# Attention with its recomputed key pairs scored late, and a patch embedding whose weights are centred before they are used

### What is the reference?

```python
h = conv_general_dilated(x, pe_w, (4, 4), 'VALID') + pe_b      # 4 images, 56x56 tokens, 64 channels
t = _layernorm(h.reshape(B, C, H * W).transpose(0, 2, 1), pe_ng, pe_nb)
...
h = _layernorm(x, ln1_g, ln1_b)                                # attention over an image's 3136 tokens
q, k, v = jnp.split(h @ qkv_w + qkv_b, 3, axis=-1)
rel_idx = coords[None, :] - coords[:, None] + (N - 1)
attn = jnp.einsum('bnc,bmc->bnm', q, k) + bias_table[rel_idx]  # table of 1023 entries, index clamped
attn = jax.nn.softmax(attn, axis=-1) * scale
out = jnp.einsum('bnm,bmc->bnc', attn, v)
```

### What does the change do?

In the embedding, the weights and the bias are centred over channels once, a one-row matmul adds the bias, ScalarE squares straight from PSUM, VectorE applies gain and scale, and GpSimd keeps the power and the offset; the loop becomes straight-line code, and loads not needed there are waited for at its end. In attention, the recomputed items 10 and 11 are scored after items 0 to 9 instead of among them, each weighted sum but that of item 11 moves one group earlier, the ring has 16 slots, and the key pairs that need a bias move from items 0, 2, 4, 6 to items 4, 5, 6, 8.

```diff
@@ patch embedding: GpSimd @@
+                    def inverse_deviation(n):
+                        e.wait_ge(on["squares_summed"].sem, on["squares_summed"].at(n + 1))
+                        e.tensor_tensor(moment[:, n % 2, 1], moment[:, n % 2, 0], neghalf[:], ALU.pow).then_inc(on["rstd_ready"].sem, 1)
+
+                    inverse_deviation(0)
+                    for n in range(G):
+                        if n + 1 < G:
+                            inverse_deviation(n + 1)
                         e.wait_ge(on["normalised"].sem, on["normalised"].at(n + 1))
-                        e.tensor_tensor(gained[:], normed[:, p], row("peg"), ALU.mult).then_inc(on["gain_applied"].sem, 1)
-                        e.wait_ge(on["gain_applied"].sem, on["gain_applied"].at(n + 1))
-                        e.tensor_tensor(group(p, w), gained[:], row("pen"), ALU.add).then_inc(on["embedded"].sem, 1)
-                        e.wait_ge(on["embedded"].sem, on["embedded"].at(n + 1))
-                    loop_groups(e, body)
+                        e.tensor_tensor(embed_group(n), normed[:, n % 2], row("pen"), ALU.add).then_inc(on["embedded"].sem, 1)
+                    e.wait_ge(on["embedded"].sem, on["embedded"].at(G))
@@ patch embedding: VectorE @@
+                    def apply_gain(n):
+                        e.wait_ge(on["squared"].sem, on["squared"].at(n + 1))
+                        e.wait_ge(on["normalised"].sem, on["normalised"].at(max(n - 1, 0)))
+                        e.tensor_tensor(cent[:, n % 2], bank[4 + n % 2][0:TP, :].rearrange("q (w c) -> q w c", c=C), row("peg"), ALU.mult
+                                        ).then_inc(on["gain_applied"].sem, 1)
+
+                    def scale(n):
+                        e.wait_ge(on["gain_applied"].sem, on["gain_applied"].at(n + 1))
+                        e.wait_ge(on["rstd_ready"].sem, on["rstd_ready"].at(n + 1))
+                        e.wait_ge(on["embedded"].sem, on["embedded"].at(max(n - 1, 0)))
+                        e.tensor_tensor(normed[:, n % 2], cent[:, n % 2], per_token(moment[:, n % 2, 1]), ALU.mult
+                                        ).then_inc(on["normalised"].sem, 1)
+
+                    step = on["weights_centred"]
+                    e.wait_ge(on["embedding_loaded"].sem, on["embedding_loaded"].at(16 * 4))
+                    take_patches(0)
+                    e.tensor_reduce(out=pemean[:], in_=pew[:], axis=AX, op=ALU.add).then_inc(step.sem, 1)
+                    e.tensor_reduce(out=bmean[:], in_=rows[0:1, ROWS.index("peb")], axis=AX, op=ALU.add).then_inc(step.sem, 1)
+                    e.wait_ge(step.sem, step.at(1))
+                    e.scalar_tensor_tensor(pew[:], pemean[:].unsqueeze(2).broadcast_to([128, GW, C]), -1.0 / C, pew[:], ALU.mult, ALU.add
+                                           ).then_inc(step.sem, 1)
+                    e.wait_ge(step.sem, step.at(2))
+                    e.scalar_tensor_tensor(bias[:], bmean[:].unsqueeze(2).broadcast_to([1, GW, C]), -1.0 / C,
+                                           rows[0:1, ROWS.index("peb")].unsqueeze(1).broadcast_to([1, GW, C]), ALU.mult, ALU.add
+                                           ).then_inc(step.sem, 1)
+                    take_patches(1)
+                    for n in range(G):
+                        e.wait_ge(on["squared"].sem, on["squared"].at(n + 1))
+                        e.tensor_reduce(out=moment[:, n % 2, 0], in_=sq[:, :, 1:C + 2], axis=AX, op=ALU.add).then_inc(on["squares_summed"].sem, 1)
+                        apply_gain(n)
+                        if n + 2 < G:
+                            take_patches(n + 2)
+                        if n:
+                            scale(n - 1)
+                    scale(G - 1)
@@ patch embedding: ScalarE @@
+                    def squares(n):
+                        e.wait_ge(on["convolved"].sem, on["convolved"].at(n + 1))
+                        e.wait_ge(on["squares_summed"].sem, on["squares_summed"].at(n))
+                        e.activation(sq[:, :, 1:C + 1], bank[4 + n % 2][0:TP, :].rearrange("q (w c) -> q w c", c=C), ACT.Square,
+                                     scale=C ** -0.5).then_inc(on["squared"].sem, 1)
@@ patch embedding: TensorE @@
+                        e.transpose(bank[2 + n % 2][:, 0:TP], patches[:].rearrange("q w i -> q (w i)"),
+                                    ident[0:TP, 0:TP]).then_inc(on["patches_transposed"].sem, 1)
+                        e.wait_ge(on["weights_centred"].sem, on["weights_centred"].at(4))
+                        e.wait_ge(on["gain_applied"].sem, on["gain_applied"].at(max(n - 1, 0)))
+                        e.wait_ge(on["cleared"].sem, on["cleared"].at(5))
+                        e.matmul(bank[4 + n % 2][0:TP, :], unit[:], bias[:].rearrange("o w c -> o (w c)"), start=True, stop=False)
...
-                        e.matmul(bank[4 + p][0:TP, :], patchT[:, p], pew[:], start=True, stop=True).then_inc(on["convolved"].sem, 1)
+                        e.matmul(bank[4 + n % 2][0:TP, :], patchT[:, n % 2], pew[:].rearrange("k w c -> k (w c)"),
+                                 start=False, stop=True).then_inc(on["convolved"].sem, 1)
@@ attention @@
-            KEPT_SLOTS = 15
+            KEPT_SLOTS = 16
-            AHEAD_ORDER = (0, 1, 2, 3, 4, 10, 5, 11, 6, 7, 8, 9, 12)
-            WEIGHTED_ORDER = (10, 0, 1, 2, 11, 3, 4, 5, 6, 7, 8, 9, 12)
-            SCORE_ORDER = (0, 1, 2, 3, -10, 4, 10, -11, 5, 11, 6, 7, -12, 8, 9, 12)
-            PAIR_OF = (0, 8, 1, 9, 2, 4, 3, 5, 6, 7, 10, 11, 12)
+            AHEAD_ORDER = (0, 1, 2, 3, 4, 5, 6, 7, 8, 9, 10, 11, 12)
+            WEIGHTED_ORDER = (10, 0, 1, 2, 3, 11, 4, 5, 6, 7, 8, 9, 12)
+            SCORE_ORDER = (0, 1, 2, 3, -10, 4, 5, -11, 6, 7, -12, 8, 9, 10, 11, 12)
+            PAIR_OF = (8, 9, 11, 4, 0, 1, 2, 6, 3, 7, 10, 5, 12)
@@ attention: TensorE, the loop over units @@
                         ahead(U + 1, 1, 1)
                         spread_maxima(U)
                         if U:
-                            weighted(U - 1, 7)
                             weighted(U - 1, 8)
+                            weighted(U - 1, 9)
                         ahead(U + 1, 2, 2)
                         if new_image(U):
                             value_side(U // QT, 2, side(U, "v2"), X)
                         ahead(U + 1, 3, 3)
                         again(U, 10, 4)
                         if new_image(U):
-                            value_side(U // QT, 0, side(U, "v0"), X)
+                            value_side(U // QT, 1, side(U, "v1"), X)
                         if U:
-                            weighted(U - 1, 9)
                             weighted(U - 1, 12)
                         ahead(U + 1, 4, 5)
-                        ahead(U + 1, 10, 6)
+                        ahead(U + 1, 5, 6)
                         again(U, 11, 7)
                         if U + 2 < UNITS:
                             query_side(U + 2, side(U, "queries"), X)
                         weighted(U, 10)
                         weighted(U, 0)
-                        ahead(U + 1, 5, 8)
+                        weighted(U, 1)
+                        ahead(U + 1, 6, 8)
                         if new_image(U):
-                            value_side(U // QT, 1, side(U, "v1"), X)
-                        ahead(U + 1, 11, 9)
-                        weighted(U, 1)
+                            value_side(U // QT, 0, side(U, "v0"), X)
+                        ahead(U + 1, 7, 9)
+                        again(U, 12, 10)
                         weighted(U, 2)
+                        weighted(U, 3)
                         weighted(U, 11)
-                        ahead(U + 1, 6, 10)
-                        ahead(U + 1, 7, 11)
-                        again(U, 12, 12)
+                        ahead(U + 1, 8, 11)
                         if new_image(U):
                             value_side(U // QT, 3, side(U, "v3"), X)
-                        weighted(U, 3)
+                        ahead(U + 1, 9, 12)
+                        ahead(U + 1, 10, 13)
                         weighted(U, 4)
-                        ahead(U + 1, 8, 13)
-                        ahead(U + 1, 9, 14)
+                        weighted(U, 5)
+                        ahead(U + 1, 11, 14)
                         ahead(U + 1, 12, 15)
-                        weighted(U, 5)
                         weighted(U, 6)
+                        weighted(U, 7)
                         turn_maxima(U + 1)
-                    for k in (7, 8, 9, 12):
+                    for k in (8, 9, 12):
                         weighted(UNITS - 1, k)
@@ attention: ScalarE @@
-                                e.wait_ge(on["scores_biased"].sem, on["scores_biased"].at(biased(U, k) + min(2, late_keys(U % QT))))
+                                late = min(late_keys(U % QT) - 2 * PAIR_OF[k], 2)
+                                if late > 0:
```

(144 more changed lines are left out.)

11 lines of the change are left out of this document (1 added, 10 removed).

### Where does the old version spend its time?

One profiled execution on the slowest core, in us unless ns is written; L12 is line 12 of the kernel. 1 busy time (PEld: TensorE's weight loads), 2 busy tenths in 40 slices (PEclk: granted clock), 3 DMA queues, 4 the chain that ended last, 5 costly groups with the idle time before them and its releaser, 6 DMA issues. The chain is left out here.

```text
span 2370.7 us, 43491 instructions
## 1 busy us (share of the span) xinstructions
PE 1961.5 (83%) x15508; PEld 941.1 (40%) x15508; DVE 1721.3 (73%) x3403; ACT 1402.4 (59%) x2295; POOL 1429.6 (60%) x734
## 2 busy tenths in 40 slices
PE   3248999979379997788579899889989986999997
PEld 0034555534235554434333333333333333444443
DVE  4568999966679998666676776776777774578774
ACT  1155776656446765556556666666666664655664
POOL 4746666622566665622467777667777775456665
PEclk9999999989589999879599999999999997999999
DMA  1000000000000000000200000000000000000000
GB/s 27 5 0 2 0 0 0 0 4 1 4 2 0 0 0 0 2 4 14 55 1 1 1 1 1 1 1 1 1 1 1 1 1 14 5 9 9 13 9 16
DMA packets 8628, 12.05 MB, mean 5 GB/s; under 512 B 4071, under 2 KB 6172, under 8 KB 8252
## 3 DMA queue, kind: packets, MB, share of 16 engines
q1 hardware_dynamic: 8508, 10.48, 1.7%
HBM read 4.05 MB, written 3.21 MB: 3 GB/s over the span
## 5 line engine op out<-in xcount | busy, mean ns | idle before, releaser
L1355 POOL TENSOR_TENSOR store<-store,spread 128x896 f32<-128x896 f32 x280 | 575.4, 2099 | 217.8 <-ACT spread L1394 205.4
L548 POOL TENSOR_TENSOR kbd<-ksb,heads 64x3136 f32<-64x3136 f32 x70 | 387.7, 5538 | 219.4 <-ACT ksb L635 219.4
L247 POOL TENSOR_TENSOR stat<-stat,neghalf 112x8 f32<-112x8 f32 x98 | 164.4, 1678 | 253.0 <-DVE stat L228 248.9
L1465 DVE TENSOR_TENSOR running<-bank,running 128x448 f32<-128x448 f32 x336 | 199.7, 623 | 128.5 <-PE bank L1204 106.6
L1377 ACT ACTIVATE store<-store 128x896 f32<-128x896 f32 x280 | 264.3, 954 | 8.1 <-POOL store L1355 8.1
L1269 PE MATMUL bank<-store,vst 128*64 128x448 f32 x1120 | 253.6, 556 | 13.0 <-ACT store L1377 10.6
L585 PE MATMUL bank<-kbd,qwin 113*64 113x392 f32 x1072 | 221.9, 519 | 3.0 <-DVE P L700 2.7
L694 DVE TENSOR_REDUCE mx<-bank 128x8 f32<-128x392 f32 x268 | 150.3, 561 | 80.3 <-PE bank L585 80.1
L1204 PE MATMUL bank<-qp,kno 64*128 64x448 f32 x784 | 179.3, 573 | 13.4 <-DVE running L1467 5.9
L1204 PE MATMUL bank<-qp,kno_late 64*128 64x448 f32 x784 | 178.0, 571 | 5.9 <-DVE running L1467 3.4
L593 PE MATMUL bank<-ident,P 128*128 128x128 f32 x1024 | 154.5, 283 | 33.3 <-DVE P L711 33.3
(11 more groups left out here) (189 smaller groups left out, 3752.0 us busy)
## 6 DMA issues: line engine op xcount, KB each, us to landing
out<-xr SPq DMA_DIRECT2D x28, 112.0 KB
kno<-kno SPq DMA_DIRECT2D x2, 784.0 KB, 7.3
kno_late<-kno_late SPq DMA_DIRECT2D x2, 784.0 KB, 8.2
px<-in_x SPq DMA_DIRECT2D x4, 196.0 KB
ew<-in_ew SPq DMA_DIRECT2D x3, 256.0 KB, 3.9
biasT<-in_ext SPq DMA_DIRECT2D x1, 704.0 KB
qwin<-in_ident SPq DMA_DIRECT2D x32, 9.4 KB
w<-in_w SPq DMA_DIRECT2D x6, 64.0 KB, 2.1
```

What stands on the lines that cost most here:

```text
L247: e.tensor_tensor(stat[:, 1, :], stat[:, 2, :], neghalf[:], ALU.pow).then_inc(on["rstd_ready"].sem, 1)
L548: e.tensor_tensor(kbd[0:C, k], ksb[:, :, 0:WN].unsqueeze(2).broadcast_to([C, NW, NH, WN]), heads[:].unsqueeze(1).unsqueeze(3).broadcast_to ...
L1355: e.tensor_tensor(kept(U, k), kept(U, k), spread[:].unsqueeze(1).broadcast_to([128, 2, HALF]), ALU.add).then_inc(on["stored_shifted"].sem, 1)
L1465: e.tensor_tensor(running[:, half], M[:, half, 0:HALF], so_far[:, half], ALU.max).then_inc(on[signal].sem, 1)
```

### How fast was the old version?

| what | before |
|---|---|
| time, median of 3 runs (range) | 2377.44 us (2372.24 to 2379.78) |
| the profiled execution: time / span | 2372.53 us / 2370.7 us |
| TensorE matmul busy | 1961.5 us (83%) |
| VectorE / ScalarE / GpSimd busy | 1721.3 / 1402.4 / 1429.6 us |
| GpSimd's subtraction of maxima (L1355), 280 times | 575.4 us, 2099 ns each |
| VectorE's whole-item maximum (L1467), 112 times | 121.7 us, 1086 ns each |
| VectorE's maxima in halves (L1465), 336 times | 199.7 us, 623 ns each |

### What happened to the run time?

New time over old: 0.9716, so faster.

The changed kernel takes 2309.43 us (median of 4 runs, 2306.55 to 2311.18) against 2377.03 us before: a ratio of 0.9716, 95% interval 0.9698 to 0.9735. The profiled execution has a span of 2304.7 us, 66.0 us less than before.

What follows compares the result with a forecast made beforehand. GpSimd was taken to bound the embedding and TensorE attention, nearly back to back. Terms of 26 us and 31 us made 57 us off 2377, so 2320 us, range 2293 to 2348.

Steps and rivals of the forecast that it cites:

- its two terms: Embedding 26 us and attention 31 us, summed to 57 us off 2377 us.
- attention's term: Attention: 1.4 us a unit saved, 0.4 us back, under a microsecond for some units; some 1.1 us by 28, 31 us.
- The terms that the forecast worked out for a usual unit: Attention: wait for joined maxima cut by 1.4 us a unit, 0.4 us given back before item 5.
- The embedding was bound by GpSimd: Embedding: 5.82 us a group; GpSimd falls to 3.4 to 3.7 us, TensorE takes 4.0; fourteen groups give about 25 us.
- The earlier start: Embedding: starting earlier on fewer loads is worth some 2 us, half of which the centring takes.
- TensorE's wait for the joined maxima: Attention, unit's end: wait falls from 1.92 to 0.5 us, 1.4 us a unit, with no ScalarE copy behind the last scores.
- One sum fewer ahead of item 5: Attention: one sum fewer stands before item 5, whose banks VectorE frees late, costing 0.4 us a unit.
- The biased pairs' move: Attention: biased pairs leave the unit's start, helping the last two or three units of each image by under a microsecond.

### Why the forecast held, and which of its terms did not

The main cause of the 66 to 68 us is twofold. The embedding no longer waits for GpSimd in turn with VectorE, which gives 24.4 us in the trace; and in attention TensorE waits less for VectorE and ScalarE, which gives most of 36.8 us over 27 units: 21.9 us by the order of items and sums, 10.0 us by moving the biased key pairs off the unit's start, and 4.9 us because in this trace TensorE's clock no longer falls in three units. The other 4.8 us lie ahead of these units and behind them, where six traces of kernels with like code differ by about as much, so no cause is named for them. The forecast was 2320 us (2293 to 2348), the time 2309.43 us; its two terms were 26 and 31 us.

That attention's term came so near is in part luck. The terms that the forecast worked out for a usual unit, one without biased key tiles and without a new image's values, gave 0.57 us, 15.4 us over the 27 units, about half of what it needed. The rest came from units that it had priced too low or not at all: 10.0 us from the biased pairs, some 6.5 us from the order in units with other work, and 4.9 us from the clock.

- **The embedding was bound by GpSimd, and TensorE at two matmuls a group would take over at about 4.0 us: this held.** A group took 5.82 us before, 4.14 us after, with TensorE never waiting and GpSimd waiting 1.26 us in each group; GpSimd's own work came to 2.91 us, below the 3.4 to 3.7 us of the forecast, as its power took 1.65 instead of 2.09 us. Fourteen times 1.68 us is 23.5 us of the 24.4 us. The earlier start, priced at 1 us after the centring of the weights, gave less: the first product with the weights began at 19.26 us instead of 19.55 us. With the new embedding alone the kernel took 2350.82 us against 2372.99 us.

- **TensorE's wait for the joined maxima would fall from 1.92 to 0.5 us, because no copy by ScalarE stands behind the last scores: this step failed.** It fell to 0.95 us in usual units and 1.01 us on average, and in units with eight biased tiles to 1.57 us only, where the moved pairs load the end of the unit (0.72 us with the pairs put back). Item 9's copy by ScalarE still stood in the way, queued behind an exponential, and VectorE waited 0.58 us for it. With that copy put first the wait was 0.64 us, a usual unit took 26.06 instead of 26.37 us, and the kernel 2302.02 us. The other 0.64 us is the chain itself: the score of item 11, then 1.09, 0.62 and 0.62 us of VectorE, against a short score and two sums of TensorE. I had counted the operations behind the last scores, but not the queue in which they wait.

- **One sum fewer ahead of item 5 would cost 0.4 us a unit: this held.** Item 5's score now waits 0.45 us for VectorE's maximum of item 3, where usual units had no such wait before. Together with the wait for the join this makes 0.97 - 0.45 = 0.52 us; measured were 0.57 us in a usual unit.

- **The biased pairs' move would help two or three units of an image by under a microsecond: mis-sized.** It gave 0.4, 1.7 and 0.5 us in the units with one, five and eight biased tiles, 10.0 us in all, where in effect 0.1 us a unit, 2.8 us, had been counted (1.1 us a unit against 1.4 - 0.4). With the pairs at their old items and the rest of the change in place the kernel took 2324.14 us, with the pairs moved and the old order 2341.07 us, against 2350.82 us with the new embedding alone. Before, in a unit with five biased tiles, the bias at item 0 stood ahead of ScalarE's copy, and that ahead of the spread of the maxima, on which the query's correction, the first recomputed score and GpSimd's start hang. TensorE then waited 0.50 us for the corrected query and 0.85 us for the bank of item 3 besides its 1.92 us; after, only 0.45 us of these two is left, and a unit's length fell from 29.01 to 26.75 us. With the new order and the pairs put back, such a unit still has waits of 0.50, 0.87 and 0.85 us and takes 28.47 us. A mean over all units hides these waits: only 8 of 28 units have five or more biased tiles.

- **Not in the forecast: two kinds of unit gain more than the usual ones.** With the new order and the pairs at their old items, the unit that transposes a new image's values became 1.29 us shorter and that with eight biased tiles 1.75 us, against 0.57 us in a usual one; units with one and five biased tiles gained no more than a usual one (0.55 and 0.54 us). That the order leaves VectorE room where it has most to do is a guess, which the units with five tiles do not bear out. Which part of the order does it, the items scored late, the sums drawn forward or the sixteenth slot of the ring, was not run apart.

- **Not in the forecast: the clock.** At the first turn of the maxima, with its wait of 2.6 to 3.1 us, TensorE's clock fell in every trace. Besides that, three units of the kernel before ran their first three to four microseconds at a granted clock of 0.57, straight behind a 1.92 us wait, and were 1.63 us longer. With the new embedding and the old attention there were seven such units, with moved pairs and the old order six, with the new order and the old pairs two (behind waits of 0.5, 0.87 and 0.85 us close together); after the whole change none, and none with the copy moved first, whose wait for the join is 0.64 us. This is one execution of each kernel, so the 4.9 us is what this trace gained and not shown to be a fixed gain. The Trainium skill, "TensorE: Matmul & The Clock Gate", section "A second HAM failure mode: psum-queue depth-cycling", describes a TensorE that idles briefly between groups of matmuls often enough for its clock to go up and down. The traces agree in that the clock fell behind short waits: 0.57 against 1.00 in the same stretch.

### What carries over to other kernels?

Where a wait returns at the end of every round, look at which engine's queue holds its last link, not only at how many operations lie behind the last matmul: here an exponential in front of a copy cost 0.31 us a round. Split the rounds by kind before pricing a change, for the mean over all hid that 8 of 28 had the most waits (3.3 us in one of them, 1.9 us in a usual one), and moving their extra work away from the serial start of the round paid 10 us, although it made the wait at the end longer in the units with most of it (1.57 instead of 0.72 us). The Trainium skill, "Perfetto Trace Analysis", section "Identifying Performance Opportunities" (Optimization Strategy), notes that one and the same gap that repeats on the engine that should be full can mean too few buffers; here 1.92 us came back 27 times, and a new order in a ring one slot larger took half of it away; which of the two did it was not run apart.

### What did the runs show of the hardware that was not expected?

TensorE's clock can fall after a single wait of 1.92 us that comes once in some 27 us, and it does not fall after each of them: with the same attention code, besides the first unit, 3 units were hit in one execution and 7 in another. A fall cost about 1.6 us; two of them, in units with eight biased tiles, which have other waits as well, cost only 0.5 and 0.7 us.

In the embedding the granted clock reads 1.00 from 17 to 80 us, yet a matmul of 512 columns takes 2.05 us, where one of 448 columns in attention takes 0.91 us at the same reading. These two rows are from the groups of TensorE after, in the embedding, and in attention:

```profile
L413 PE MATMUL bank<-pew,patchT 128*112 128x512 f32 x28 | 28.7, 1128 | 0.0
```

```profile
L1250 PE MATMUL bank<-kno_late,score 64*128 64x448 f32 x28 | 12.8, 536 | 0.0
```

Each matmul is two of the instructions that are counted here. The runs do not tell why one of 512 columns takes 1128 ns and one of 448 columns 536 ns. The number of weight rows is not it, as the bias with its single row takes 2.04 us as well; a lower clock that the rows do not record is one reading of it. The Trainium skill, "TensorE: Matmul & The Clock Gate", section "Seeing it yourself", warns that the records of the clock on this chip have been seen to be unreliable; no run here tests it.
